# Layer 0 for half of the groups as split f16 products between the units of layer 1

### What does this kernel compute?

```python
x = x + einsum('bct,bcd->bdt', x, W0[cond])                     # layer 0: one 32 x 32 matrix per sequence
h = einsum('bti,bir->btr', x, lora_A[slot])                     # layer 1: linear layer with a rank-16 adapter
x = x + einsum('bti,oi->bto', x, W1) + b1 + 2 * einsum('btr,bro->bto', h, lora_B[slot])
...                                                             # layer 2: linear layer with gated experts
...                                                             # layer 3: long convolution by kernels from log_dt, A, C
```

### What was edited?

Groups 0 to 3 stay as they were. For groups 4 to 7, `x` and `w0_diag` are split into f16 halves (`x16`, `w016`), and three products per 128 x 128 piece, with x stationary, give the turned result directly, with no copy and no turn. One such group stands behind each unit of layer 1's first half. The first unit takes its three kinds of products in order, four by four. ScalarE and VectorE make the new halves; VectorE's block copies, the low halves of the weights and the turn of the rates change places; TensorE does one unit of the second half ahead of the products with `lora_A`.

```diff
+        NF = NG0 // 2
+        x16 = toep_flat[:, K0:K0 + NF * T].bitcast(F16).rearrange("p (c g n) -> p c g n", c=2, g=NF)
+        K0 += NF * T
+        w016 = toep_flat[:, K0:K0 + NF * P].bitcast(F16).rearrange("p (c g n) -> p c g n", c=2, g=NF)
+        K0 += NF * P
...
+        for g in range(NF):
+            add_unit(("x1n", g), g % 2)
         for g in range(NG0):
-            add_unit(("x1n", g), g % 2)
             add_unit(("l0", g), 2 + g % 4)
-        add_unit(("z", 0), 7)
+        add_unit(("z", 0), 1)
         for m in range(KC):
             add_unit(("l1", (m, 0)), (6, 7, 0, 1)[m])
         for i in range(NGA // 2):
...
             sp.dma_start(w2_nat[:, :, :], W2.rearrange("(k p) i -> p k i", p=P)).then_inc(w2_in, 16)
-            for g in range(NG0):
+            for g in range(3):
                 await_unit(sp, ("x1n", g))
             sp.dma_start(a2_nat, A2.rearrange("e r i -> (e r) i")).then_inc(a2_in, 16)
             sp.dma_start(wr_nat, Wr).then_inc(a2_in, 16)
...
             x1_natural(0)
-            for g in range(NG0):
-                if g + 1 < NG0:
+            for g in range(NF):
+                if g + 1 < NF:
                     x1_natural(g + 1)
+                x1_high(g)
+            def x0_high(g):
+                act.wait_ge(x_in[g], 16)
+                nc.scalar.activation(x16[:, 0, g - NF, :], x_sb[:, g, :], ACT.Copy).then_inc(x0_hi, 1)
+            x0_high(NF)
+            act.wait_ge(w0_ready, NG0)
+            nc.scalar.activation(w016[:, 0], w0_diag[:, NF:, :], ACT.Copy).then_inc(w016_hi, 1)
+            for g in range(NF + 1, NG0):
+                x0_high(g)
+            for g in range(NF, NG0):
                 x1_high(g)
...
             rates = small[:, 2, :]
             link(V.scalar_tensor_tensor(rates, q, 1.0, p2, ALU.add, ALU.mult))
             rate, dt = small[:, 2, 0:N], small[:, 2, N:N + 1]
-            w0_blocks_of(3, 5)
-            w1t_low(1)
             dve.wait_ge(ai_in, 16)
             V.tensor_scalar(zcat[:, 0], rate.unsqueeze(1).to_broadcast([NH, 2, N]), dt, -1.0, ALU.mult, ALU.mult).then_inc(z_ready, 1)
             V.tensor_scalar(zcat[:, 1], sAi[:, :].unsqueeze(1).to_broadcast([NH, 2, N]), dt, None, ALU.mult).then_inc(z_ready, 1)
             dre, dim = zcat[:, 0, 0, :], zcat[:, 1, 0, :]
+            w0_blocks_of(3, 4)
+            w1t_low(1)
             x1_low(0)
             w1t_low(2)
             x1_low(1)
-            w0_blocks_of(5, 8)
             w1t_low(3)
             x1_low(2)
+            w0_blocks_of(4, NG0)
             x1_low(3)
 
+            def x0_low(g):
+                dve.wait_ge(x0_hi, g - NF + 1)
+                V.tensor_tensor(x16[:, 1, g - NF, :], x_sb[:, g, :], x16[:, 0, g - NF, :], ALU.subtract).then_inc(x0_ready, 1)
+            x0_low(NF)
+            dve.wait_ge(w016_hi, 1)
+            V.tensor_tensor(w016[:, 1], w0_diag[:, NF:, :], w016[:, 0], ALU.subtract).then_inc(w016_ready, 1)
+            x0_low(NF + 1)
+            x0_low(NF + 2)
             await_unit(dve, ("z", 0))
             V.tensor_scalar(bias_sb[:, :], ps(("z", 0))[:, 2 * NH:2 * NH + KC], S1, None, ALU.mult).then_inc(bias_ready, 1)
             z0 = ps(("z", 0))[:, 0:2 * NH].rearrange("p (a h) -> p a h", a=2)
             V.tensor_copy(zh[0:N], z0[0:N, :, 0:HH])
             V.tensor_copy(zh[N:P], z0[N:P, :, HH:NH]).then_inc(free_of(("z", 0)), 1)
+            x0_low(NF + 3)
             x1_low(4)
             x1_low(5)
             x1_low(6)
...
             layer0(0)
-            for g in range(NG0):
-                if g + 1 < NG0:
+            for g in range(NF):
+                if g + 1 < NF:
                     layer0(g + 1)
                 turn1(g)
-                if g == NG0 - 4:
-                    pe.wait_ge(z_ready, 2)
-                    pe.wait_ge(b1_in, 16)
-                    claim(pe, ("z", 0))
-                    nc.tensor.transpose(ps(("z", 0))[:, 2 * NH:2 * NH + KC], b1_nat, ident[0:KC, 0:KC])
-                    transposes(("z", 0), [zcat[:, i].rearrange("h c n -> h (c n)") for i in range(2)], NH, NH)
+            def layer0_split(g):
+                pe.wait_ge(x0_ready, g - NF + 1)
+                pe.wait_ge(w016_ready, 1)
+                claim(pe, ("l0", g))
+                for k in range(KC):
+                    for n, (a, b) in enumerate(PARTS_USED):
+                        last = mm(ps(("l0", g))[:, k * P:(k + 1) * P], x16[:, a, g - NF, k:T:KC], w016[:, b, g - NF, :],
+                                  start=(n == 0), stop=(n == len(PARTS_USED) - 1))
+                last.then_inc(full_of(("l0", g)), 1)
+            def turn_rates():
+                pe.wait_ge(z_ready, 2)
+                pe.wait_ge(b1_in, 16)
+                claim(pe, ("z", 0))
+                nc.tensor.transpose(ps(("z", 0))[:, 2 * NH:2 * NH + KC], b1_nat, ident[0:KC, 0:KC])
+                transposes(("z", 0), [zcat[:, i].rearrange("h c n -> h (c n)") for i in range(2)], NH, NH)
 
...
                 key = ("l1", (m, n))
                 claim(pe, key)
                 M = slice(m * P, (m + 1) * P)
+                cols = slice(n * HALF, (n + 1) * HALF)
+                if (m, n) == (0, 0):
+                    pe.wait_ge(w1t_hi, KC)
+                    pe.wait_ge(x1_hi, NF)
+                    for k in range(KC):
+                        mm(ps(key)[:, :], w1t[:, 0, k, M], xt16[:, 0, k, cols], start=(k == 0), stop=False)
+                    for k in range(KC):
+                        await_read(pe, ("w1t", k))
+                        mm(ps(key)[:, :], w1t[:, 1, k, M], xt16[:, 0, k, cols], start=False, stop=False)
+                    for g in range(NF):
+                        await_read(pe, ("l0", g))
+                    for k in range(KC):
+                        mm(ps(key)[:, :], w1t[:, 0, k, M], xt16[:, 1, k, cols], start=False, stop=False)
+                    return
                 for k in range(KC):
-                    if (m, n) == (0, 0):
-                        await_read(pe, ("w1t", k))
-                    product(ps(key)[:, :], [(lambda a: w1t[:, a, k, M], lambda b: xt16[:, b, k, n * HALF:(n + 1) * HALF])],
+                    product(ps(key)[:, :], [(lambda a: w1t[:, a, k, M], lambda b: xt16[:, b, k, cols])],
                             first=(k == 0), final=False)
...
 
-            for g in range(NG0 // 2):
-                await_read(pe, ("l0", g))
             for m in range(KC):
                 l1_main(m, 0)
+                if m == 0:
+                    turn_rates()
+                layer0_split(NF + m)
             for g in range(NG0 // 2, NG0):
                 await_read(pe, ("l0", g))
 
+            l1_main(0, 1)
             for j in range(NGA):
                 key = ("la", j // 2)
                 pe.wait_ge(la_ready, j + 1)
@@ -1114,7 +1171,6 @@
                                       stop=(k == KC - 1 and n == 2))
                 if j % 2 == 1:
                     last.then_inc(full_of(key), 1)
-            l1_main(0, 1)
             l1_main(1, 1)
             for m in range(KC):
```

More of the change, by code:

```diff
@@ L328, in cond_resid_kernel @@
         x1_hi = sem("x1_hi")
+        x0_hi = sem("x0_hi")
+        x0_ready = sem("x0_ready")
+        w016_hi = sem("w016_hi")
+        w016_ready = sem("w016_ready")
         la_scaled = sem("la_scaled")
```

### What does the profiler show before the change?

One profiled execution on the slowest core, in us unless ns is written; L12 is line 12 of the kernel. 1 busy time (PEld: TensorE's weight loads), 2 busy tenths in 40 slices (PEclk: granted clock), 3 DMA queues, 4 the chain that ended last, 5 costly groups with the idle time before them and its releaser, 6 DMA issues.

```text
span 114.0 us, 2828 instructions
## 1 busy us (share of the span) xinstructions
PE 104.0 (91%) x1083; PEld 63.3 (55%) x1083; DVE 78.3 (69%) x226; ACT 53.0 (47%) x94; POOL 19.0 (17%) x35
## 2 busy tenths in 40 slices
PE   2966996999999999999999999999999999999930
PEld 0326463654447647855799546445464646666720
DVE  5339898849969989999594999930244334766870
ACT  0043686579972398997499000341322223433200
POOL 6277786680000000000000000000000000000030
PEclk9999999999999999999999999999999999999999
DMA  0956998942269500000000000015999999998684
GB/s 13 316 162 163 268 300 208 279 100 51 60 228 290 54 1 3 0 0 0 6 0 0 6 0 3 0 23 150 310 362 349 347 351 349 350 349 288 173 214 111
DMA packets 23476, 17.77 MB, mean 156 GB/s; under 512 B 11532, under 2 KB 20096, under 8 KB 23464
## 3 DMA queue, kind: packets, MB, share of 16 engines
q1 hardware_dynamic: 21472, 14.77, 44.4%
q10 hardware_dynamic: 1320, 1.58, 4.5%
q0 software_dynamic: 672, 1.26, 3.9%
HBM read 15.42 MB, written 2.18 MB: 154 GB/s over the span
## 4 chain that ended last, share of the span: by engine, by line
PE 77%; POOL 7%; DMA 5%; issue 4%; DVE 3%; ACT 1%; POOLq 0%; DVEq 0%
PE bank L1067 51%; PE bank L1205 11%; PE bank L1022 9%; POOL w_blocks L458 6%; DMA w_blocks<-in_L_cond_weights_dram,w_index 3%; PE bank L1042 3%; PE bank L1111 2%; DMA cond_bc<-in_itok_B_dram 2%; DVE arena L999 1%; DVE conv_out L996 1%; PE bank L1150 1%; DVE w_diag L737 1%; ACT conv_out L513 1%; POOL out_dram L482 0%; POOLq L83 0%
## 5 line engine op out<-in xcount | busy, mean ns | idle before, releaser
L1067 PE MATMUL bank<-w2t,x2t 128*128 128x512 f16 x96 | 21.9, 379 | 0.0
L1067 PE MATMUL bank<-xt,w1t 128*128 128x512 f16 x96 | 21.4, 379 | 0.0
L1067 PEld LDWEIGHTS bank<-w2t,x2t 128*128 128x128 f16 x96 | 9.2, 98 | 10.8 <-ACT x_sb L629 0.3
L482 POOL DMA_DIRECT2D out_dram<-arena x2 | 1.0, 526 | 84.4 <-DVE arena L999 84.4
L1067 PEld LDWEIGHTS bank<-xt,w1t 128*128 128x128 f16 x96 | 9.2, 98 | 10.5
L989 DVE TENSOR_TENSOR xt<-bank,xt 128x512 f16<-128x512 f32 x8 | 5.5, 691 | 13.3 <-ACT xt L634 13.3
L1205 PE MATMUL bank<-toep,xt 128*32 128x256 f16 (+3 forms) x408 | 14.4, 292 | 0.0
L1205 PEld LDWEIGHTS bank<-toep,xt 128*32 128x32 f16 x408 | 9.6, 97 | 4.7 <-issue 1.2
L634 ACT ACTIVATE xt<-bank 128x512 f16<-128x512 f32 x8 | 4.8, 595 | 11.4 <-PE bank L1022 11.4
L1042 PE MATMUL bank<-x_sb,w_diag 128*128 128x512 f32 x16 | 8.4, 617 | 1.0 <-DVE w_diag L737 0.9
L458 POOL DMA_INDIRECT w_blocks<-in_L_cond_weights_dram,w_index x8 | 7.9, 982 | 4.3 <-DVE w_index L720 2.2
(11 more groups left out here) (158 smaller groups left out, 161.3 us busy)
## 6 DMA issues: line engine op xcount, KB each, us to landing
toep<-conv_kernels SPq DMA_DIRECT2D x8, 1024.0 KB, 12.7
x_sb<-in_x_dram SPq DMA_DIRECT2D x8, 256.0 KB, 3.3
out_dram<-arena SPq DMA_DIRECT2D x22, 64.0 KB, 2.2
arena<-in_L_cond_W_dram ACTq DMA_DIRECT2D x1, 1024.0 KB, 6.3
arena<-in_L_cond_lora_As_dram SPq DMA_DIRECT2D x32, 32.0 KB, 2.1
arena<-in_L_cond_W_dram SPq DMA_DIRECT2D x1, 1024.0 KB, 5.2
out_dram<-arena ACTq DMA_DIRECT2D x6, 64.0 KB, 1.9
x_sb<-in_L_cond_A_dram SPq DMA_DIRECT2D x1, 256.0 KB
```

Of the source, the lines that this page charges most:

```text
L1067: last = mm(dst, lhs(a), rhs(b), start=first and i == 0, stop=final and i == n - 1)
```

### How long did it take before?

| what | us |
|---|---|
| median of three runs | 116.55 (116.27 to 116.95) |
| the profiled execution | 115.75 |
| its span | 114.0 |
| TensorE busy | 104.0 (91%) |
| VectorE busy | 78.3 (69%) |
| ScalarE busy | 53.0 (47%) |
| GpSimd busy | 19.0 (17%) |

### What was expected?

The prediction took VectorE's queue behind group 7's late low half as the bound: adapter products 7.3 us later, nothing given back behind them, plus 0.5 us for unplaced waits. It forecast 124.3 us, range 121.8 to 126.8 us.

### Did it help?

Slower: a run takes 9.6% more time than it did.

The changed kernel takes 127.58 us as the median of six runs (126.88 to 128.57) against 116.56 us (116.27 to 116.95) before: 11.0 us more, a ratio of 1.096 (95% interval 1.091 to 1.101). The profiled execution took 126.88 us with a span of 125.0 us, against 115.75 us and 114.0 us.

A forecast was written before the change was run, and what follows sets the result against it.

The forecast's parts named there:

- The main cause: VectorE's queue up to the adapter's low halves stays behind group 7's low half, expected near 34.6 us instead of 26.4 us.
- late start: TensorE's adapter products start 7.3 us later, their low half ready near 50.6 us, after TensorE stands some 6 us.
- What the change wins on TensorE: Layer 1's first half with four splits of 0.73 us ends at 33.2 us, against 35.4 us before.
- the last term of the sum: 0.5 us added for waits between TensorE and VectorE that the prediction could not place.
- The other side: If TensorE's order alone set the end and VectorE's queue had room: 2.2 us won less 1.4 us wait, about 115.8 us.

### Why was the prediction right and where it was wrong?

**The main cause was named, and its time was right.** The change takes layer 0's groups 4 to 7 from before layer 1 and puts each behind one of its first four units. ScalarE and VectorE work in program order, and everything that layer 1's adapter needs (angles, the halves of lora_A and lora_B, a long angle reduction, the masked products and their halves) stands in their queues behind the halves of group 7. These now come when the fourth unit is done: VectorE's low half started at 33.65 us instead of 25.72 us, and TensorE, out of other work, stood for 5.7 us before its adapter products, which started at 50.45 us instead of 43.33 us. This late start is 7.1 of the 11.0 us. The prediction had 50.6 us and a stop of some 6 us. That the queue is the cause is shown by a kernel that left TensorE's order and the late group 7 as they are and changed the order on ScalarE and VectorE alone: the adapter products started at 44.01 us, and the kernel took 120.08 us instead of 127.58 us. With the four groups moved forward together instead, all added work kept, they started at 44.22 us, and it took 120.50 us.

**What the change wins on TensorE was forecast right too, and it is not worth anything here.** 0.73 us were forecast for a split group and 33.2 us for the end of the first half of layer 1 with its splits; measured were 0.67 us and 33.0 us, against 35.4 us before. But before the change the adapter products already started right behind VectorE's first low half of the adapter (its operations from 42.30 us, the products at 43.33 us). TensorE's earlier finish can only become waiting there, unless VectorE's queue gets shorter too; it got longer, 81.5 us busy instead of 78.3 us.

**The step that failed is the last term of the sum: 0.5 us for all that comes on top of the late start.** The prediction put the start of the adapter products 7.3 us later (7.1 measured), let the rest of TensorE's queue follow unchanged, and added 0.5 us for waits that it could not place. In the profile 3.9 us came on top of the 7.1. Of these 1.9 us are TensorE's clock: granted whole before the stop, it fell while TensorE stood, was 0.50, that is 1.2 instead of 2.4 GHz, in the first 4 us behind it, and the 36 adapter products took 6.01 instead of 4.09 us. With the stop filled by products that nothing reads, the clock stayed whole and they took 4.09 us. The Trainium skill, "TensorE: Matmul & The Clock Gate", Part 1 (the HAM clock gate), says that the throttled clock is the state of rest, that activity releases it, and that the two levels are 1.2 and 2.4 GHz. By that rule, the traces agree: 0.50 behind the stop, 1.00 where it was filled.

The other 2.0 us are at the end: the store of the convolution's kernels was waited for 2.7 instead of 1.6 us, the first convolutions stood 0.8 us for their loads and started 0.9 us later still, and the end came 1.1 us later behind the last ones. Filling the stop gave these back as well (122.81 us in all, 4.8 us less than the change), and the same products placed at the very end of TensorE's program gave nothing (127.53 us). Filling the smaller stop of the kernel with reordered queues brought the wait for the store back from 2.8 to 1.6 us (117.75 us in all), but left the end 9.1 us behind the start of the last convolutions, where it was 8.2 us before the change. So in these runs the late store and loads go with TensorE's stop, and not with the program's length; how a stop at 45 us reaches a store at 83 us no run shows, and the cause of the late end stays open.

**The range was too narrow for this.** Its upper end, 126.8 us, held the late start with 3 us of room above the sum's 123.85 us; the measured 127.58 us lie 0.8 us above it. A sum that forecasts a stop of 6 us, where the kernel before has hardly one, had to ask what runs differently behind it.

**The other side did not come about.** The prediction had said that the kernel would take about 115.8 us if TensorE's order alone set the end. That would have needed room in VectorE's queue. Even with the queues reordered and TensorE's stop of 2.8 us filled, the kernel took 117.75 us against 116.50 us. In its profile the adapter products still waited 0.49 us for VectorE and started at 44.23 us, 0.9 us later than before the change, and the end, 9.1 us behind the start of the last convolutions, has another 0.9 us.

### What carries over to other kernels?

Moving work later on one engine moves everything that other engines have in their queues behind its results, whether it needs them or not; before such a move, read in the timeline of the consuming engines what stands behind the wait, and put what doesn't depend on it ahead. Where the next meeting point is already set by the other engine (here TensorE's adapter products at 43.33 us, right behind VectorE's operations from 42.30 us), a faster TensorE wins nothing. And a long new stop of TensorE can cost more than its length: here 5.7 us of stop brought 1.9 us of slow clock behind it. The store was late too in the kernels with such a stop, in a way that stays open.

### What did the runs show of the hardware?

In the kernel with the four groups moved forward together, the granted clock was 0.57 over the 4 us behind a stop of 3.23 us, and the adapter products took 5.76 us. In the profile of the kernel with reordered queues a stop of 2.80 us was followed by a clock of 1.00, and so were stops of 1.62 to 1.72 us in the others. But two other executions of the kernel with reordered queues had a mean clock of 0.971 and 0.968 instead of the profile's 0.996, so one profile does not show that a stop of 2.80 us leaves the clock whole each time.

The wait for the store of the convolution's kernels was 1.6 us in the three profiles in which TensorE never stood longer than 2.1 us (before the change, and the two kernels in which idle products filled a stop), and 2.7 to 3.0 us in the four with a stop of 2.8 us or more. One profile of each is no proof of a mechanism.

In the kernel with reordered queues two small VectorE operations (32 x 64), which took 0.17 and 0.18 us in the changed kernel, took 0.74 and 1.55 us, from 24.57 and 25.34 us on, where they fell beside GpSimd's two table products. GpSimd's timeline there:

```profile
23.37 1.90 POOL L482 TENSOR_TENSOR toep<-zh,powers 128x768 f32<-128x768 f32 x1 [2.78 <-DVE zh L818]
25.23 1.47 POOL L484 TENSOR_TENSOR toep<-zh,powers 128x768 f32<-128x768 f32 x1
```

Each of the two ends just behind one of GpSimd's (25.31 behind 25.27 us, 26.89 behind 26.70 us). The Trainium skill, "SBUF — State Buffer", section "SBUF: two separate sides", says that the two engines share one pair of ports as an exclusive lock: a GpSimd operation, or a VectorE operation in a two-port mode or with two inputs in SBUF (this only against a GpSimd operation that reads SBUF), holds it for its whole length when it starts first, and the other is blocked. By that rule, the trace agrees, with 1.55 us beside an operation of 1.47 us; in which mode the two VectorE operations ran no run shows.
